# Attention sum of a graph network: four value loads of a group by one engine, ScalarE copies the exponentials

### Which function is being tuned?

```python
a = jnp.exp(a - amax[edge_dst])
a = a / (jax.ops.segment_sum(a, edge_dst, num_segments=n)[edge_dst] + 1e-12)
ns = jax.ops.segment_sum(vs * a[..., None], edge_dst, num_segments=n).reshape(n, H * H0)
nv = jax.ops.segment_sum(vv * a[..., None, None], edge_dst, num_segments=n).reshape(n, H * H1, 3)
...
return x + _merge(os_, ov)
```

### What was edited?

SyncE now loads all four units of the even groups, ScalarE all four of the odd ones, so each engine reads four tile numbers at once for every second group instead of two for every group. SyncE still stores every group. ScalarE also does the copy of the exponentials into `prod`, two groups ahead, once the matmuls that read that buffer are done; TensorE waits for it by a new semaphore, `e_ready`. VectorE no longer copies.

```diff
-        def load(engine, kind, g, m, first):
+        def load(engine, kind, g, m):
             reached(engine, s["p_ready"], g - RUN + 1)
             engine.sem_inc(T["past"], 1)
-            _, tiles = nc.values_load_multi_w_load_instructions(T["unit_tile"][0:1, bass.ds(g * STREAMS + first, 2)], engines=[kind], min_val=0, max_val=S.tiles - 1)
+            _, tiles = nc.values_load_multi_w_load_instructions(T["unit_tile"][0:1, bass.ds(g * STREAMS, STREAMS)], engines=[kind], min_val=0, max_val=S.tiles - 1)
             for j, t in enumerate(tiles):
-                engine.dma_start(V[m][:, first + j, :], values[bass.ds(t * P, P), :]).then_inc(loaded[m], 16)
+                engine.dma_start(V[m][:, j, :], values[bass.ds(t * P, P), :]).then_inc(loaded[m], 16)
@@ sync
-                for g in range(RUN):
-                    load(sp, mybir.EngineType.SP, g, g, 0)
+                for g in range(0, RUN, 2):
+                    load(sp, mybir.EngineType.SP, g, g)
                 with sp.Fori(0, n // RUN - 1) as i:
                     for m in range(RUN):
                         g = i * RUN + m
-                        load(sp, mybir.EngineType.SP, g + RUN, m, 0)
+                        if m % 2 == 0:
+                            load(sp, mybir.EngineType.SP, g + RUN, m)
                         store(g, i, m)
@@ scalar
-                for g in range(RUN):
-                    load(act, mybir.EngineType.Activation, g, g, 2)
-                with act.Fori(1, n // RUN) as i:
+                def factors(g, b):
+                    reached(act, s["agg_ready"], STREAMS * (g - 1))
+                    nc.scalar.activation(prod[b][:, :, FEAT:MSG2], scores[:, :, bass.ds(g * STREAMS, STREAMS)].rearrange("p h j -> p j h"),
+                                         ACT.Copy).then_inc(s["e_ready"], 1)
+                for g in range(1, RUN, 2):
+                    load(act, mybir.EngineType.Activation, g, g)
+                for g in range(2):
+                    factors(g, g)
+                with act.Fori(0, n // RUN - 1) as i:
                     for m in range(RUN):
-                        load(act, mybir.EngineType.Activation, i * RUN + m, m, 2)
+                        g = i * RUN + m
+                        factors(g + 2, m % 2)
+                        if m % 2:
+                            load(act, mybir.EngineType.Activation, g + RUN, m)
+                for g in range(n - RUN, n - 2):
+                    factors(g + 2, g % 2)
@@ vector, products
-                    nc.vector.tensor_copy(prod[b][:, :, FEAT:MSG2], e)
@@ tensor
                         pe.wait_ge(s["s_ready"], g + 1)
+                        pe.wait_ge(s["e_ready"], g + 1)
                         pe.wait_ge(s["p_ready"], g + 1)
```

More of the change, by code:

```diff
@@ L1707, in attend_units @@
 def attend_units(nc, T, D, S, U, values, scores, partial):
-    names = ["v_in0", "v_in1", "v_in2", "v_in3", "sums_out0", "sums_out1", "sums_out2", "sums_out3", "zero_ready", "s_ready", "p_ready", "agg_ready", "acc_ready"]
+    names = ["v_in0", "v_in1", "v_in2", "v_in3", "sums_out0", "sums_out1", "sums_out2", "sums_out3", "zero_ready", "e_ready", "s_ready", "p_ready", "agg_ready", "acc_ready"]
     with phase(nc, names) as s, ExitStack() as st:
```

### What did one profiled run look like?

The page is one execution under the profiler, slowest core; times in us unless marked ns, Lnnn a source line. Parts: engine busy times, 40 slices in busy tenths (PEclk is TensorE's granted clock), DMA queues, the critical chain, the costliest instruction groups (busy, mean ns, idle before and its releaser), DMA issues. The chain is left out here.

```text
span 10634.1 us, 191490 instructions
## 1 busy us (share of the span) xinstructions
PE 6400.7 (60%) x41678; PEld 4166.5 (39%) x41678; DVE 6692.3 (63%) x20438; ACT 3359.0 (32%) x11623; POOL 5893.0 (55%) x5392
## 2 busy tenths in 40 slices
PE   5766736777713777777777730223656666666664
PEld 2444424555511666666666630001322222222222
DVE  4777744666533888888888834444346666666664
ACT  1000011000000455555555520000135555555553
POOL 2777743777730566665656520001138888888883
PEclk6888866666655888888888865555557776777776
DMA  2555552444454333333333322444257878888786
GB/s 72 152 152 152 152 153 61 116 115 114 112 93 40 79 83 85 83 84 82 84 84 83 84 56 74 134 134 91 45 145 143 144 142 144 143 143 144 143 144 155
DMA packets 1104711, 1179.94 MB, mean 111 GB/s; under 512 B 336369, under 2 KB 940236, under 8 KB 1104278
## 3 DMA queue, kind: packets, MB, share of 16 engines
q0 software_dynamic: 341248, 645.24, 31.1%
q1 hardware_dynamic: 510934, 409.76, 13.7%
q10 hardware_dynamic: 252480, 124.41, 4.4%
HBM read 716.45 MB, written 465.60 MB: 111 GB/s over the span
## 5 line engine op out<-in xcount | busy, mean ns | idle before, releaser
L953 PE MATMUL psum<-L3e_prod,L3e_S 128*128 128x480 f32 x1616 | 1174.0, 849 | 926.2 <-ACT L3e_msg L915 888.5
L1261 POOL DMA_INDIRECT msg_Gs<-table_s,msg_mi x808 | 819.7, 1015 | 1166.6 <-DMA msg_y<-direction 980.4
L799 POOL DMA_INDIRECT agg<-L3e_msg,L3e_idx x808 | 1315.9, 1629 | 246.2 <-issue 218.8
L550 POOL DMA_INDIRECT L1u_G<-table_short,L1u_mi x912 | 899.7, 987 | 434.5 <-issue 256.0
L550 POOL DMA_INDIRECT L0u_G<-table_short,L0u_mi x912 | 899.6, 986 | 423.8 <-issue 239.5
L790 POOL DMA_INDIRECT L3e_G<-table,L3e_mi x808 | 798.5, 988 | 521.7 <-DVE L3e_mi L821 273.2
L1262 POOL DMA_INDIRECT msg_Gd<-table_d,msg_mi x808 | 840.1, 1040 | 273.6 <-issue 273.6
L953 PEld LDWEIGHTS psum<-L3e_prod,L3e_S 128*128 128x128 f32 x1616 | 385.5, 272 | 1420.8 <-issue 1294.6
L1537 PE MATMUL psum<-msg_wl,msg_RT 128*128 128x128 f32 (+1 forms) x4848 | 869.1, 328 | 60.2 <-ACT msg_RT L1438 56.7
L1537 PEld LDWEIGHTS psum<-msg_wl,msg_RT 128*128 128x128 f32 (+1 forms) x4848 | 803.0, 241 | 126.0 <-ACT msg_RT L1438 99.3
L915 ACT ACTIVATE L3e_msg<-psum 128x480 f32<-128x480 f32 x808 | 456.9, 566 | 1129.2 <-DMA agg<-L3e_msg,L3e_idx 1113.4
(11 more groups left out here) (448 smaller groups left out, 16828.8 us busy)
## 6 DMA issues: line engine op xcount, KB each, us to landing
partial<-L0u_acc SPq DMA_DIRECT2D x228, 320.0 KB
values<-msg_V ACTq DMA_DIRECT2D x202, 320.0 KB
L3e_row<-in_src_row SPq DMA_DIRECT2D x202, 256.0 KB, 4.6
partial_count<-L1u_acc SPq DMA_DIRECT2D x228, 226.0 KB
att_V<-values ACTq DMA_DIRECT2D x456, 80.0 KB, 1.9
att_V<-values SPq DMA_DIRECT2D x456, 80.0 KB, 1.9
msg_at<-in_attr SPq DMA_DIRECT2D x202, 130.0 KB
L3e_at<-in_pair SPq DMA_DIRECT2D x202, 128.0 KB, 2.1
```

Source lines behind the costliest of these rows:

```text
L550: pool.indirect_dma_start(G[m][:, j, :], None, table, bass.IndirectOffsetOnAxis(mi[m][:, j:j + 1], 0)).then_inc(gathered[m], 16)
L799: pool.indirect_dma_start(agg[t], bass.IndirectOffsetOnAxis(idx[b][:, t:t + 1], 0), msg[t][:, :], None, compute_op=ALU.add).then_inc(added ...
L953: nc.tensor.matmul(AGG[t % 2][:, 0:msg_w], Sk[b][:, t, :], prod[t][:, :], start=True, stop=True).then_inc(s["agg_ready"], 1)
L1261: pool.indirect_dma_start(Gs[b][:, t, :], None, table_s, bass.IndirectOffsetOnAxis(mi[b][:, t:t + 1], 0)).then_inc(gathered[b], 16)
```

### How long did it take before?

| | us |
|---|---|
| measured, median of 3 (lowest to highest) | 10642.83 (10637.43 to 10644.12) |
| the profiled execution's own time | 10635.83 |
| span of its profile | 10634.1 |
| first `att_V` load issued to last product of the phase | 6613.8 to 7317.0 |
| VectorE busy in the stretch 6900 to 7000 | 48.13 of 100 |
| TensorE matmuls busy in the same stretch | 25.56 of 100, granted clock 0.50 (1.2 GHz) |
| ScalarE computing, same stretch | 0.00 |
| share of the DMA engines busy, same stretch | 0.49, at 134 GB/s |
| VectorE's copy of the exponentials, one | 0.178 |
| a value load, from issue to landing | 1.7 least, 1.9 median, 2.6 most |

### What happened to the run time?

Faster: a run takes 1.2% less time than it did.

The changed kernel took 10,521.66 us (median of 4, 10,510.55 to 10,526.57) against 10,643.48 us before in the same comparison: ratio 0.9884, 95% interval 0.9867 to 0.9901, or 122 us less. The profiled execution took 10,510.55 us, with a span of 10,508.8 us.

What follows compares the result with a forecast made beforehand. SyncE's instruction stream was taken to bound the phase; a pair of groups at 2.0 + 1.75 + 2 x 0.61 = 4.97 us saves 141 us. Predicted 10,505 us, 8 times in 10 between 10,465 and 10,560.

Steps and rivals of the forecast that it cites:

- The cause: In the profiled phase, SyncE's own instruction stream sets the period, 3.10 us a group, and still would after the change.
- SyncE is the late one: SyncE issues its last load 7.0 us after ScalarE's last: ScalarE waits for free buffers, SyncE is late.
- The sum: SyncE's work for a pair of groups: 2.0 + 1.75 + 2 x 0.61 = 4.97 us, saving 141 us over 228 groups.
- two stores with the steps before them: Part of SyncE's pair of groups: 2 x 0.61 us.
- where both engines' loads meet: Waits where SyncE's and ScalarE's bursts meet were expected to add a little to SyncE's period.
- the load issues: Four load issues on SyncE in each pair of groups were put at 1.75 us; two took 0.87 us before.
- The read: SyncE's read of tile numbers: 0.56 us whatever it brings, about 0.2 us per further value, 2.0 us estimated for four values.
- The copy: VectorE's copy, 0.18 us a group, was off the path, so removing it adds nothing.
- The side feared: ScalarE, waiting for matmuls between loads, delivers late: a pair takes 6.4 us instead of 6.2, about 10,665 us; slower: 0.03.
- The first copy: The first exponentials come after two loads on ScalarE, losing 3 us once.
- The whole time: Whole kernel at 10,505 us, 8 times in 10 between 10,465 and 10,560; faster by over 0.2%: 0.93.

### Why was the prediction right, and which terms were off?

**The cause.** In this phase SyncE's own instructions set the period, before the change and after it. Before, a group took it 3.10 us: the read of two tile numbers with the register work, two load issues, one store. Of the phase's 705.6 us it waited 2.4, and 3.8 of 595.7 after the change. The change lets one read serve four loads, and a pair of groups takes 5.2 us instead of 6.2. With the changed loads alone, and the copy left on VectorE, the phase took 598.5 us, with the whole change 595.7, before it 705.6. Where SyncE was made to read in two halves again, the phase grew by 92.2 us; the same on ScalarE left it at 595.6 us. Where the stores were taken from SyncE and given to GpSimd, the phase fell from 705.6 to 557.7 us in the kernel before and from 595.7 to 511.9 us in the changed one.

**SyncE is the late one.** The prediction read this from SyncE's last load issue, 7.0 us after ScalarE's last, and from a stream that its own instructions fill. Right: work added to SyncE or taken from it moved the phase by 92.2, 147.9 and 83.8 us, and the same work added to ScalarE did not. The profile of the kernel before puts VectorE's wait, 364.9 us, down to the DMA, and by the row alone one would think of bandwidth or latency; but the DMA engines were busy for 0.49 of the time, and went to 0.64 in the changed kernel with the stores given to GpSimd. The Trainium skill says in "Trainium Kernel Development and Optimization", section Key Constraints, that DMAs of SyncE's, ScalarE's and GpSimd's queues run on the same 16 DMA engines, and that issuing from several engines "only saves the sequencer's issue time". The runs agree on the second point, and the issue time was no small thing here: giving the stores to GpSimd took 147.9 us off the phase of the kernel before. That the three queues share the DMA engines no run here tests.

**The sum.** Forecast for a pair: 2.0 us from the last store to the first load issue, 1.75 for four load issues, 1.22 for two stores with the steps before them, 4.97 in all and 141 us saved. Measured: 1.98, 1.95 and 1.28, together 5.2, and 109.9 us saved in the phase. No wait had to be added where both engines' loads meet. The term that failed is that of the load issues. It counted 0.43 us for each, half of the 0.87 us of two; but an issue lasts 0.33 us and the next starts 0.54 us after it, so four take 3 x 0.54 + 0.33 = 1.95. The rows of before had it: 0.87 us for two issues, 0.333 us for one. That is 0.20 us a pair, 23 us of the 31 by which the saving in the phase was forecast too high; the stores' 0.06 us are 7 more, and the 1.98 in place of 2.0 takes 2 back.

**The read.** The forecast took one read at 0.56 us, whatever it brings, and each further value at 0.2 us. That gave 2.0 us from the last store to the first load issue, and 1.98 was measured, but both parts were wrong. A read of four took 0.31 us in the median, not 0.56. The gap grew all the same, from 1.6 to 1.98 us. Instruction by instruction in SyncE's queue, a further value takes 0.25 us (0.15 of register work, 0.02 for the check, the rest between them), and the gaps in which the loop turns, the longer ones, are now one in two instead of one in four. That the errors met was luck.

**The copy.** Forecast to add nothing, though it took 0.18 us a group from VectorE. Right: moved alone it gave 707.4 us in the phase against 705.6, and 10,640.11 us against 10,641.08 in all.

**The side feared.** The strongest way to a slower kernel was that ScalarE, waiting for matmuls between its loads, comes late. It did not: TensorE waited 11.2 us in all for the copies, and a second read of tile numbers on ScalarE cost nothing. The first copy, which now comes after two loads on ScalarE, cost little: from the first load issue to the first matmul the profile has 6.4 us (6602.6 to 6609.0), 4.7 before (6613.8 to 6618.5), where 3 us more were forecast.

**The whole time.** 10,505 us forecast, 10,521.66 measured, a gain of 122 us against 138. The phase alone gives 110. The rest is no more than the scatter of the other phases: three kernels whose phases took 595.6, 595.7 and 598.5 us measured 10,528.66, 10,521.66 and 10,535.37 us.

### What carries over to other kernels?

When the row says that an engine waits for a DMA though the loads are buffered four deep, look at the engine that issues them: if its instructions follow each other without a wait, it is the likely limit, though it counts as idle. A last issue well after that of the engine with the same duty points the same way, but its absence says little: in the changed kernel SyncE's last load issue came 0.8 us after ScalarE's (7191.4 and 7190.6), and SyncE still set the period. The waits of its own queue, 3.8 us in 595.7, were the surer sign. Then the cheapest ways are fewer reads into registers for the same number of DMAs, and giving part of the DMAs to an engine with nothing to do; the second brought more here than the first (147.9 us of the phase against 109.9). Price a run of n issues by the distance of their starts, not by the busy time divided by n.

### What did the runs show of the hardware that was not expected?

- A read of two numbers from on-chip memory into registers took longer than a read of four, on both engines and in all kernels profiled: medians of 0.47 to 0.56 us on SyncE for two and 0.30 to 0.37 for four, on ScalarE 0.49 to 0.50 and 0.31. Why was not tried.
- A store issued by GpSimd occupied it for 0.54 us, one by SyncE for 0.35 us, and landed no sooner on the whole: 1.9 us in the median against 2.0 in the changed kernel, 2.2 against 1.7 in the kernel before.
- Loads of the same size landed 0.4 us later in the median after the change (2.3 us against 1.9). That both engines issue four in a row doesn't explain it: with the changed loads alone, and the copy left on VectorE, the median was 1.9 us. Why stays open. It cost nothing that the phase shows: SyncE's stream alone, at 5.2 us a pair, accounts for the phase.
- Reads of two numbers on SyncE got shorter when it no longer issued stores: 0.48 us in the median against 0.56 in the kernel before, though in the changed kernel with two reads they took 0.47 us beside the stores.
